# Candidate scan of a GRU into accumulator columns, and other loads at the start and one store at the end

### Which function is being tuned?

```python
ss = emb @ W_emb + b_emb; scale, shift = split(ss)      # emb: (4, 512)
xn = rms_norm(x, g_norm) * (1 + scale) + shift
q, k, v = heads(xn @ W_qkv)                             # 16 heads of 32
q, k = rms_norm(q, g_q), rms_norm(k, g_k)
o = softmax(q @ k.T * 32**-0.5) @ v
x = x + o + o @ W_out
# GRU, 512 steps one after the other, h starts as emb
gi = x_t @ W_ih + b_ih; gh = h @ W_hh + b_hh
r = sigmoid(gi_r + gh_r); z = sigmoid(gi_z + gh_z)
n = tanh(gi_n + r * gh_n); h = (1 - z) * n + z * h
out = x + all h
```

### What was edited?

It has three parts. The candidate scan writes columns 256 to 271 of the PSUM bank whose gate sums it has just used, and the tanh reads them there; the SBUF tile `v_pair` goes. At the start, the condition vectors are loaded as contiguous rows, turned by one TensorE transpose and copied out of PSUM by VectorE; `g_q` and `g_k` are loaded once and not once per head. The first batch comes in two halves, W_emb in four, W_qkv in six parts with the columns of the first four heads first; nothing waits for W_emb before W_qkv is issued. The raw rows are turned first, the normalised rows no longer wait on TensorE for scale and shift, and these are made by two wide operations. W_out, W_ih and the biases are issued by SyncE and not by GpSimd. At the end, one transfer stores the last block's rows.

```diff
+        vectors = sb("vectors", [P, P])
-        v_pair = sb("v_pair", [P, 16, 2])
+        EMB_BANK, VECTORS_BANK = SC[3], SC[2]
+        def arguments(step, half):
+            return ps[:, step_banks(step)[1 + half], 2 * P:2 * P + 16]
...
         @block.sync
-            sp.dma_start(xb[:], x[0].rearrange("(t p) f -> p t f", p=P)).then_inc(ld_x, 16)
-            sp.dma_start(wemb, nat(W_emb)).then_inc(ld_emb, 16)
-            sp.wait_ge(ld_emb, 16)
-            sp.dma_start(wqkv[:], nat(W_qkv)).then_inc(ld_wqkv, 16)
+            x_rows = x[0].rearrange("(t p) f -> p t f", p=P)
+            sp.dma_start(xb[:, 0:2, :], x_rows[:, 0:2, :]).then_inc(ld_x_first, 16)
+            sp.dma_start(xb[:, 2:4, :], x_rows[:, 2:4, :]).then_inc(ld_x, 16)
+            for k in range(KT):
+                sp.dma_start(wemb[:, k, :], W_emb[P * k:P * k + P, :]).then_inc(ld_emb[k], 16)
+            for a in range(3):
+                sp.dma_start(wqkv[:, :, D * a:D * a + P], nat(W_qkv)[:, :, D * a:D * a + P]).then_inc(ld_wqkv_first, 16)
+            for a in range(3):
+                sp.dma_start(wqkv[:, :, D * a + P:D * a + D], nat(W_qkv)[:, :, D * a + P:D * a + D]).then_inc(ld_wqkv_rest, 16)
+            sp.wait_ge(ld_wqkv_rest, 48)
+            sp.dma_start(wout[:], nat(W_out)).then_inc(ld_wout, 16)
+            sp.dma_start(wih[:], nat(W_ih)).then_inc(ld_wih, 16)
...
-            for b in range(B):
-                send_rows(N_BLK - 1, b)
-            sp.wait_ge(st_out, 16 * B * N_BLK)
+            sp.wait_ge(s["rows_ready"], KT * N_BLK)
+            sp.dma_start(out[:, T - BLK:T, :], out_rows).then_inc(st_out, 16)
+            sp.wait_ge(st_out, 16 * B * (N_BLK - 1) + 16)
...
         @block.tensor
-            pe.wait_ge(ld_cond, 16 * (KT + 2))
-            pe.wait_ge(ld_emb, 16)
+            pe.wait_ge(ld_cond, 16 * 3)
+            pe.wait_ge(s["ident_ready"], 1)
+            rows = N_COND + N_BEMB + N_GN
+            nc.tensor.transpose(ps[:, VECTORS_BANK, 0:rows], vectors[0:rows, :], ident[0:rows, 0:rows]).then_inc(s["vectors_ps"], 1)
...
             for k in range(KT):
+                pe.wait_ge(ld_emb[k], 16)
                 for j in range(4):
...
-            pe.wait_ge(s["mod_ready"], 1)
             for c in range(KT):
+                if SC[c] == EMB_BANK:
+                    pe.wait_ge(s["embT_done"], 1)
...
-            pe.wait_ge(ld_wqkv, 16)
+            pe.wait_ge(ld_wqkv_first, 48)
...
+                    if n == TT:
+                        pe.wait_ge(ld_wqkv_rest, 48)
...
         @block.scalar
-            for k in range(KT):
-                act.dma_start(condT[:, k, :], cond[:, P * k:P * k + P].rearrange("b p -> p b"),
-                             allow_slow_non_contiguous=True).then_inc(ld_cond, 16)
-            act.dma_start(bembT[:], b_emb.rearrange("(k p) -> p k", p=P), allow_slow_non_contiguous=True).then_inc(ld_cond, 16)
-            act.dma_start(gnT[:], g_norm.rearrange("(k p) -> p k", p=P), allow_slow_non_contiguous=True).then_inc(ld_cond, 16)
-            for hh in range(4):
-                act.dma_start(g_row[:, 0, hh, :], g_q.partition_broadcast(P)).then_inc(ld_g, 16)
-                act.dma_start(g_row[:, 1, hh, :], g_k.partition_broadcast(P)).then_inc(ld_g, 16)
+            act.dma_start(vectors[0:N_COND, :], cond.rearrange("b (k p) -> (b k) p", p=P)).then_inc(ld_cond, 16)
+            act.dma_start(vectors[N_COND:N_COND + N_BEMB, :], b_emb.rearrange("(c p) -> c p", p=P)).then_inc(ld_cond, 16)
+            act.dma_start(vectors[N_COND + N_BEMB:N_COND + N_BEMB + N_GN, :], g_norm.rearrange("(c p) -> c p", p=P)).then_inc(ld_cond, 16)
+            act.dma_start(g_row[:, 0, :], g_q.partition_broadcast(P)).then_inc(ld_g, 16)
+            act.dma_start(g_row[:, 1, :], g_k.partition_broadcast(P)).then_inc(ld_g, 16)
...
                     nc.scalar.activation(elements(step, half).rearrange("p (e s) -> p e s", s=3)[:, :, 0:3:2],
-                                         v_pair[:, 8 * half:8 * half + 8, 1].unsqueeze(2).broadcast_to([P, 8, 2]),
+                                         arguments(step, half)[:, 1:16:2].unsqueeze(2).broadcast_to([P, 8, 2]),
                                          ACT.Tanh).then_inc(s[n_name], 1)
...
         @block.vector
                     return nc.vector.tensor_tensor_scan(
-                        v_pair[:].rearrange("p e s -> p (e s)")[:, first:first + 16],
+                        arguments(step, half),
                         r_pair[:].rearrange("p e s -> p (e s)")[:, first:first + 16],
                         znT[:, half, 16:32], 0.0, ALU.mult, ALU.add)
```

More of the change, by code:

```diff
@@ L78, in attention_gru_kernel @@
         ident = sb("ident", [P, P])
-        g_row = sb("g_row", [P, 2, 4, DH])
+        g_row = sb("g_row", [P, 2, DH])
+        vectors = sb("vectors", [P, P])
         condT = sb("condT", [P, KT, B])
@@ L158, in attention_gru_kernel @@
         X_BANKS = (PO, PJ[0], PJ[1], PM)
+        EMB_BANK, VECTORS_BANK = SC[3], SC[2]
+        N_COND, N_BEMB, N_GN = B * KT, 2 * KT, KT
         GI_BANKS, ROW_BANK = (6, 7), 7
-        (ld_cond, ld_emb, ld_wqkv, ld_wout, ld_wih, ld_whh, ld_bias, ld_gi0, ld_gi1, ld_gi2, ld_gi3, ld_x, ld_g, st_gi, st_out) = (
-            sem(n) for n in ("ld_cond", "ld_emb", "ld_wqkv", "ld_wout", "ld_wih", "ld_whh", "ld_bias", "ld_gi0", "ld_gi1", "ld_gi2", "ld_gi3",
+        (ld_cond, ld_emb0, ld_emb1, ld_emb2, ld_emb3, ld_wqkv_first, ld_wqkv_rest, ld_x_first, ld_wout, ld_wih, ld_whh, ld_bias, ld_gi0, ld_gi1, ld_gi2, ld_gi3, ld_x, ld_g, st_gi, st_out) = (
+            sem(n) for n in ("ld_cond", "ld_emb0", "ld_emb1", "ld_emb2", "ld_emb3", "ld_wqkv_first", "ld_wqkv_rest", "ld_x_first", "ld_wout", "ld_wih", "ld_whh", "ld_bias", "ld_gi0", "ld_gi1", "ld_gi2", "ld_gi3",
                              "ld_x", "ld_g", "st_gi", "st_out"))
         s = {n: sem(n) for n in (
-            "ident_zero", "ident_ready", "emb_done", "bemb1", "gn_ready", "pm_zero", "embT_done", "mod_ready", "gk_ready",
+            "ident_zero", "ident_ready", "vectors_ps", "cond_ready", "emb_done", "bank_zero", "embT_done", "mod_sum", "mod_ready", "gk_ready",
             "ssq_done", "rstd_done", "xr_ready", "xn_ps", "xnT_dve", "xnT_act", "x_ps",
@@ L186, in attention_gru_kernel @@
         ld_gi = (ld_gi0, ld_gi1, ld_gi2, ld_gi3)
+        ld_emb = (ld_emb0, ld_emb1, ld_emb2, ld_emb3)
         def gi_landed(block_no, wave):
@@ L203, in _ @@
             nat = lambda w: w.rearrange("(k p) n -> p k n", p=P)
-            sp.dma_start(xb[:], x[0].rearrange("(t p) f -> p t f", p=P)).then_inc(ld_x, 16)
-            sp.dma_start(wemb, nat(W_emb)).then_inc(ld_emb, 16)
-            sp.wait_ge(ld_emb, 16)
-            sp.dma_start(wqkv[:], nat(W_qkv)).then_inc(ld_wqkv, 16)
+            x_rows = x[0].rearrange("(t p) f -> p t f", p=P)
[10 more added lines that the diff above has]
+            sp.dma_start(wih[:], nat(W_ih)).then_inc(ld_wih, 16)
+            for j in range(4):
+                quarter = slice(QD * j, QD * j + QD)
+                for tile, source in ((b_in, b_ih), (b_hid, b_hh)):
+                    sp.dma_start(tile[quarter, :].rearrange("p (n x) -> p n x", x=QD),
+                                 source.rearrange("(n j x) -> j n x", j=4, x=QD)[j].partition_broadcast(QD)
+                                 ).then_inc(ld_bias, 16)
             for b in range(B):
                 sp.wait_ge(s["xT_ready"], (b * KT + KT))
+                sp.wait_ge(s["xr_ready"], b * TT + TT)
                 if b < B - 1:
@@ L281, in _ @@
             rms_of_rows(0)
[L283 to L290, removed]
             await_on_pool(s["gk_ready"], 1)
@@ L299, in _ @@
                     await_on_pool(s["qkrs_done"], n + 1)
-                    nc.gpsimd.tensor_tensor(norm_qk[:, n % 2].rearrange("p (h d) -> p h d", d=DH),
-                                            g_row[:].rearrange("p a h d -> p (a h) d"),
-                                            qk_rs[:, n % 2, :].unsqueeze(2).broadcast_to([P, 8, DH]), ALU.mult).then_inc(s["norm_done"], 1)
+                    nc.gpsimd.tensor_tensor(norm_qk[:, n % 2].rearrange("p (a h d) -> p a h d", a=2, d=DH),
+                                            g_row[:].unsqueeze(2).broadcast_to([P, 2, 4, DH]),
+                                            qk_rs[:, n % 2, :].rearrange("p (a h) -> p a h", a=2).unsqueeze(3).broadcast_to([P, 2, 4, DH]),
+                                            ALU.mult).then_inc(s["norm_done"], 1)
                     if n % N_TILES == 8 and n // N_TILES < B - 1:
@@ L320, in transpose @@
                 return nc.tensor.transpose(dst, src, ident[:])
-            pe.wait_ge(ld_cond, 16 * (KT + 2))
-            pe.wait_ge(ld_emb, 16)
-            pe.wait_ge(s["pm_zero"], 1)
+            pe.wait_ge(ld_cond, 16 * 3)
+            pe.wait_ge(s["ident_ready"], 1)
+            rows = N_COND + N_BEMB + N_GN
+            nc.tensor.transpose(ps[:, VECTORS_BANK, 0:rows], vectors[0:rows, :], ident[0:rows, 0:rows]).then_inc(s["vectors_ps"], 1)
```

(41 more changed lines are left out.)

### What did one profiled run look like?

One profiled execution on the slowest core, in us unless ns is written; L12 is line 12 of the kernel. 1 busy time (PEld: TensorE's weight loads), 2 busy tenths in 40 slices (PEclk: granted clock), 3 DMA queues, 4 the chain that ended last, 5 costly groups with the idle time before them and its releaser, 6 DMA issues.

```text
span 2218.3 us, 129719 instructions
## 1 busy us (share of the span) xinstructions
PE 2141.1 (97%) x58384; PEld 1693.7 (76%) x58384; DVE 1239.9 (56%) x4460; ACT 1150.6 (52%) x4603; POOL 204.8 (9%) x235
## 2 busy tenths in 40 slices
PE   5999999999899999999999999999999999999998
PEld 3665666655688888888888888888888888888776
DVE  2665666657355555555555555555555555555554
ACT  2775665757144445454545445454545445454544
POOL 4333333322200000000000000000000000000000
PEclk9999999999999999999999999999999999999999
DMA  6000000001100001010100000010001000000000
GB/s 218 1 1 21 1 20 1 1 1 58 38 19 22 19 24 28 18 27 17 29 16 26 20 26 22 20 30 17 27 18 28 17 26 20 26 22 20 27 5 13
DMA packets 41083, 55.00 MB, mean 25 GB/s; under 512 B 9424, under 2 KB 34000, under 8 KB 40528
## 3 DMA queue, kind: packets, MB, share of 16 engines
q1 hardware_dynamic: 34112, 38.81, 5.6%
q0 software_dynamic: 1584, 7.73, 0.9%
q10 hardware_dynamic: 4832, 0.15, 0.1%
HBM read 29.90 MB, written 16.78 MB: 21 GB/s over the span
## 4 chain that ended last, share of the span: by engine, by line
PE 88%; DVE 5%; ACT 4%; issue 2%; ACTq 1%; POOL 1%; DMA 0%; SPq 0%; POOLq 0%; DVEq 0%
PE ps L502 58%; PE ps L320 7%; PE ps L406 7%; PE ps L488 7%; PE ps L427 3%; PE ps L443 3%; DVE znT L851 3%; PE ps L374 2%; ACT xb L689 2%; DVE xb L862 2%; ACT z_trip L686 2%; POOL qk_rs L298 0%; ACTq L575 0%; DMA seeds<-gi_spill 0%; ACTq L576 0%
## 5 line engine op out<-in xcount | busy, mean ns | idle before, releaser
L502 PE MATMUL ps<-wqkv,xb 128*4 128x128 f32 x49152 | 1472.3, 273 | 39.1 <-DVE xb L862 29.4
L502 PEld LDWEIGHTS ps<-wqkv,xb 128*4 128x4 f32 x49152 | 1219.8, 87 | 277.5 <-DVE xb L862 231.7
L686 ACT ACTIVATE z_trip<-znT 128x8 f32<-128x8 f32 x1024 | 218.3, 213 | 365.1 <-DVE znT L851 365.1
L862 DVE TENSOR_TENSOR_SCAN xb<-z_trip,xb 128x24 f32<-128x24 f32 x1024 | 213.1, 208 | 291.2 <-ACT xb L689 291.2
L867 DVE STREAM_TRANSPOSE rT<-ps 128x128 f32<-128x128 f32 x512 | 162.3, 317 | 344.3 <-PE ps L502 344.3
L851 DVE STREAM_TRANSPOSE znT<-ps 128x128 f32<-128x128 f32 x1024 | 313.0, 306 | 63.8 <-PE ps L502 2.7
L680 ACT ACTIVATE r_pair<-rT 128x16 f32<-128x16 f32 x512 | 111.6, 218 | 434.2 <-DVE rT L867 434.2
L488 PE MATMUL ps<-wih,x1T 128*32 128x256 f32 (+1 forms) x4096 | 235.7, 326 | 0.0
L689 ACT ACTIVATE xb<-v_pair 128x16 f32<-128x16 f32 x1024 | 222.7, 217 | 13.7 <-DVE v_pair L856 0.7
L856 DVE TENSOR_TENSOR_SCAN v_pair<-r_pair,znT 128x16 f32<-128x16 f32 x1024 | 196.4, 192 | 35.6 <-DVE znT L851 0.8
L406 PE MATMUL ps<-wqkv,xnT 128*128 128x384 f32 x512 | 200.5, 498 | 0.0
(11 more groups left out here) (75 smaller groups left out, 981.3 us busy)
## 6 DMA issues: line engine op xcount, KB each, us to landing
gi_spill<-gi_image SPq DMA_DIRECT2D x64, 192.0 KB, 2.1
seeds<-gi_spill SPq DMA_DIRECT2D x228, 32.0 KB
seeds<-gi_spill SPq DMA_DIRECT2D x284, 16.0 KB
xb<-in_x SPq DMA_DIRECT2D x4, 1024.0 KB, 6.5
out<-xb SPq DMA_DIRECT2D x64, 64.0 KB, 2.2
wqkv<-in_L_cond_W_qkv SPq DMA_DIRECT2D x1, 3072.0 KB, 11.9
wih<-in_L_cond_W_ih POOLq DMA_DIRECT2D x1, 3072.0 KB, 14.5
wqkv<-in_L_cond_W_hh POOLq DMA_DIRECT2D x1, 3072.0 KB, 11.1
```

The lines of the kernel that those rows point to most:

```text
L502: last = nc.tensor.matmul(ps[QD * j:QD * j + B, bank, 0:P], hist_flat[:, first:first + 3 * B - 2:3], weights, start=False, stop=False, ski ...
L686: nc.scalar.activation(z_trip[:, 8 * half:8 * half + 8, 2], znT[:, half, 0:16:2], ACT.Sigmoid).then_inc(s[z_name], 1)
L862: return nc.vector.tensor_tensor_scan(next_elements(step, half), z_trip[:].rearrange("p e s -> p (e s)")[:, 24 * half:24 * half + 24], ele ...
```

### How fast was the old version?

| | |
|---|---|
| time, median of 3 runs | 2216.08 us (2215.71 to 2216.1) |
| profiled execution: its time, its span | 2220.15 us, 2218.3 us |
| busy share PE, PEld, DVE, ACT, POOL | 97%, 76%, 56%, 52%, 9% |
| granted TensorE clock, mean | 0.999 |
| first and second matmul stretch of L502 near the end | start at 2205.14 and 2208.28 us |
| L320 MATMUL on xr, x16, and on xb, x16 | from 25.90 us for 3.65 us; from 29.34 us for 3.19 us |
| L576, the last condition load | issued from 8.86 us for 3.03 us |
| L814 MEMSET in SBUF, 128x816 | 738 ns |
| L862 scan, new state | 208 ns |
| L232, the last four stores | issued from 2214.94 us for 1.72 us |

### What happened to the run time?

Run time went down by 1.4%.

The changed kernel takes 2183.83 us (median of 4 runs, 2183.49 to 2185.68) against 2216.09 us for the kernel before: a ratio of 0.9855, 95% interval 0.9838 to 0.9873, or 32.3 us less.

A forecast was written before the change was run, and what follows sets the result against it. Latency of the GRU's loop was taken to set the pace, with the start all on the path. 2216 - 14 (start) - 15 (GRU) - 1 (end) = 2186, with a little off for full steps 2188 us, range 2174 to 2206.

The forecast's parts named there:

- 15 us for the recurrence: GRU: ScalarE's tanh loses 0.03 us by reading PSUM, 512 x 0.03 = 15 us; 0 to 25 us allowed.
- half a's tanh is once in the loop: GRU: only half a's tanh counts in the loop setting the step, so 0.03 us is gained 512 times, 15 us.
- The prediction's own slower case: GRU: scan into PSUM takes 0.07 us longer, adding 0.02 us per half, some 20 us: 2221 us; chance of slower 0.07.
- The second term: GRU: writing PSUM costs VectorE nothing more, as 485 ns for 512 elements and 738 ns for 816 in SBUF fit one line.
- Full steps: GRU steps with input matmuls keep TensorE nearly full and may give less; a little off moves 2186 to 2188 us.
- the first projection near 18 us: Start: first projection moves from 32.37 us to near 18 us, 14 us less, all on the path; 11 to 16 allowed.
- 12.5: Start: condition loads take some 3 us, so squares and norms end near 12.5 us.
- The failed term: Start: one set of transposes takes 3.65 us before the evacuations and the first projection.
- three issues of 0.43 us saved: End: three store issues of some 0.43 us fall away, saving about 1 us.

### Why the time came out within the range but 4 us below the forecast

The main cause of the 32 us is twofold. The GRU's step fell from 3.144 to 3.098 us because the candidate scan now leaves its result in PSUM, where ScalarE's tanh reads it: 21.6 us over 511 steps. And the first projection starts at 16.2 us instead of 32.4: 16.2 us. The single store at the end gives 2.9 us back. (These are from the two profiled executions, whose spans differ by 34.5 us.) With the scan's result alone put back to SBUF, the kernel took 2205.2 us and its step 3.142 us.

**The GRU: mechanism right, size too small.** The forecast was 15 us for the recurrence: ScalarE's tanh gets 0.03 us shorter by reading PSUM, and "half a's tanh is once in the loop". The tanh's gain was read correctly from rows of other shapes: 311 - 280 = 31 ns there, 217 - 186 = 31 ns here. The failed step is the count. In each step VectorE first finishes half a, then transposes, scans and updates half b, and the next step's r sums wait for half b. Both tanhs are on the loop. With only half b's scan result back in SBUF the step was 3.120 us, midway, where "only half a" asked for 3.098. The prediction's own slower case had added its delay in each half; its forecast of the gain had not. The second term, that writing PSUM costs VectorE nothing, was off too: the scan took 200 ns instead of 192. The memsets that this was read from were no proof for a scan with its reads. So a half brings 31 - 8 = 23 ns, two bring 46, and 511 x 0.046 = 23.5 us. The steps took 21.6 us less: scattered longer steps add up to 10.1 us above the median after and 8.1 before, and what makes them long was not tried.

The Trainium skill, page "VectorE: DVE Perf Modes", section "The TRN2 errata — SBUF-src ops pay a fixed extra latency per instruction", gives ScalarE a fixed 224 cycles from SBUF and 172 from PSUM at 1.2 GHz; by our estimate from that page the tanh would gain 43 ns. The traces agree in direction, and their 31 ns decide.

**Full steps.** The forecast took 2 us off for steps that also carry input matmuls and so keep TensorE nearly full. That was needless: their median fell from 3.144 to 3.098 us (348 steps), that of steps with neither input matmuls nor output rows from 3.143 to 3.097 (103 steps). TensorE's 97% busy is modelled, and the profile's chain of waits ran over TensorE's matmuls alone from 1500 to 1512 us before the change, in full steps. But TensorE's weight load had stood idle 0.16 us for half b's state even in such a step, and that was the room.

**The start: right in kind, 2 us too cautious.** The forecast had the first projection near 18 us, and it came at 16.2. The norms were done at 10.7 us, not 12.5, but that was not on the path; the last quarter of W_emb, for which TensorE waited until 12.7 us, was. The failed term is the transposes of the normalised rows: counted 3.65 us for 16 as in the trace before, they took 1.97, and that is 1.7 of the 1.8 us. The 3.65 us were those of TensorE's lower clock. In a run whose ScalarE first issued six slow loads, TensorE had waited 7.4 us before the same 16; its granted clock was 0.50, 1.2 GHz, one transpose took 421 ns, and all 16 took 4.22 us. In the kernel before the change TensorE had waited 8.55 us, and one took 421 ns as well. The profile prints 1.00 for that stretch, but the durations are those of the lower level. In the changed kernel TensorE had been at work, with short waits, since 6.1 us; at 1.00, 2.4 GHz, one took 273 ns. The Trainium skill, page "TensorE: Matmul & The Clock Gate", section "What's actually happening", states these two levels, with the throttled one as the default; the 0.50 after TensorE's idle time agrees.

Both parts of the start were needed. With W_qkv again one transfer behind W_emb, the projection came at 23.2 us. With the slow loads again on ScalarE's queue ahead of its squares, while the computation used the fast ones, it came at 25.8 us. Either obstacle alone costs 7 to 10 us, so the 16.2 us can't be split between them. The other edits of the start (the raw rows turned first, the two wide operations for scale and shift, the parts of the first batch and of W_emb, the loads moved from GpSimd to SyncE) were not undone one by one, so their share is open.

**The end: wrong sign.** The forecast counted three issues of 0.43 us saved. The issue did shrink, from 1.72 to 0.66 us, but the stretch from the first issue to the end grew from 3.4 to 6.3 us, as one transfer kept about four packets under way instead of nine: its packets took 4.3 us instead of 1.8, and the first of them came 1.3 us after the issue instead of 0.8. It had 4 small packets under 512 B beside its 128 of 2 KB; the four stores had 16 each. With four stores put back, the time from the last step's first transpose to the end was 8.4 us again. The Trainium skill, page "DMA: Bandwidth & Descriptors", section "Why a DMA increments its semaphore by 16 and not by 1", says that a transfer uses the largest number of engines up to 16 that divides the slowest dimension of both sides. Here the output side's slowest dimension is the batch, 4, and that rule gives 4 engines; each of the four stores has 32 rows on either side and gets 16. The 3.8 packets under way, the two tenths of the DMA share, and the 4 small packets against 16 for each store agree.

**The slower outcome.** The prediction's way to 2221 us was a scan that takes 0.07 us longer into PSUM. It took 0.008 us longer.

### What carries over to other kernels?

Before costing an operation in a recurrence, follow the chain through a whole period and count how often it stands there: two halves that share one engine and feed one next step are in series, and a gain counts twice. Try PSUM for a small operand that VectorE hands to ScalarE, if a bank is free at that time: here the reader gained 31 ns and the writer lost 8. Before taking a matmul's duration from an old trace, look at how long TensorE had waited ahead of it: it may be that of the lower clock. Before merging transfers, look at the merged one's outermost dimension, here 4 where each part had 32 rows; at the very end of a kernel the landing counts, not the issue.

### What did the runs show of the hardware?

- A ScalarE activation of 128x16 float32 took 186 ns from PSUM and 217 from SBUF; a VectorE scan of 16 elements took 200 ns into PSUM and 192 into SBUF.
- The issue of a load that turns a vector element by element across partitions held ScalarE's queue for 0.5 to 4.0 us each: six of them, put back there, took 11.2 us, where the three row loads, from 0.74 us, had all been issued by 2.1 us.
- ScalarE's two copies of the seeds into PSUM, which nobody touched, went from a mean of 263 and 368 ns to 276 and 380 with the change. With half b's scan in SBUF they were at medians of 263 and 368 again, though half a's scan still wrote PSUM. They follow half b's tanh directly; why they grow is open, and they are not on the chain.
- A store of 128 rows of 2 KB to an output of 4 times 32 rows went out as one transfer with 3.8 packets under way at a time, in 4.3 us; as four transfers of 32 rows, with 8.7, in 1.8 us.
- After TensorE had stood idle for 7.4 and 7.9 us, its granted clock was 0.50 in two runs. 16 transposes took 4.22 us at it, against 1.97 at 1.00, one of them 421 ns against 273. A late start therefore cost more than its own length: 7.0 us became 8.7.
